# Conv and channel attention on one core: attention products a mix behind their inputs, normalising on GpSimd, batch-norm statistics of the copied mix

**Trace summary.** One profiled execution on the slowest core, in us unless ns is written; L12 is line 12 of the kernel. 1 busy time (PEld: TensorE's weight loads), 2 busy tenths in 40 slices (PEclk: granted clock), 3 DMA queues, 4 the chain that ended last, 5 costly groups with the idle time before them and its releaser, 6 DMA issues.

```text
span 1359.1 us, 25002 instructions
## 1 busy us (share of the span) xinstructions
PE 1218.3 (90%) x8358; PEld 724.3 (53%) x8358; DVE 921.0 (68%) x1940; ACT 582.9 (43%) x1111; POOL 131.8 (10%) x134
## 2 busy tenths in 40 slices
PE   5665999999999888989988599999999997999896
PEld 5663544544444466666665444454444455565554
DVE  4888666666666478788777666666666645767765
ACT  2332233233233566666555123323323346766762
POOL 4000000000000023333333300000000000000000
PEclk9886999999999899999999699999999998999998
DMA  9755444444444314355544374444444400233212
GB/s 162 157 115 206 136 129 122 135 132 123 131 134 112 48 28 138 121 143 143 143 96 96 107 263 129 126 132 131 125 130 134 127 23 1 96 143 142 98 48 96
DMA packets 141542, 163.07 MB, mean 120 GB/s; under 512 B 67536, under 2 KB 133328, under 8 KB 137504
## 3 DMA queue, kind: packets, MB, share of 16 engines
q1 hardware_dynamic: 140400, 161.80, 43.0%
q10 hardware_dynamic: 1072, 0.35, 0.2%
HBM read 135.94 MB, written 26.18 MB: 119 GB/s over the span
## 4 chain that ended last, share of the span: by engine, by line
issue 43%; PE 33%; DVE 19%; ACT 2%; POOL 2%; DMA 1%; DVEq 0%; POOLq 0%; ACTq 0%; SPq 0%
PE ps L638 18%; PE ps L623 3%; PE ps L616 3%; DVE zs L1100 2%; DVE xball L1298 2%; PE ps L693 2%; DVE zs L1204 2%; DVE xball L1352 2%; PE ps L784 2%; PE ps L719 2%; DVE sg L1070 2%; POOL rstd L550 2%; DVE var L1192 2%; DVE xball L1218 1%; DMA xs<-x 1%
## 5 line engine op out<-in xcount | busy, mean ns | idle before, releaser
L909 ACT ACTIVATE zs<-ps 127x448 f32 (+1 forms) x128 | 120.7, 943 | 431.1 <-PE ps L638 431.1
L638 PE MATMUL ps<-xs,tabs 128*128 128x432 f16 (+3 forms) x1344 | 251.5, 343 | 4.1 <-DVE xs L1151 3.2
L638 PE MATMUL ps<-xs,mb 128*128 128x432 f16 (+3 forms) x1344 | 249.7, 342 | 0.0
L1147 DVE CAST xs<-xs 128x448 f16<-128x448 f32 x128 | 50.4, 394 | 213.0 <-ACT xs L903 213.0
L638 PEld LDWEIGHTS ps<-xs,tabs 128*128 128x128 f16 x1344 | 126.7, 98 | 125.7 <-issue 18.5
L638 PEld LDWEIGHTS ps<-xs,mb 128*128 128x128 f16 x1344 | 126.4, 98 | 120.0 <-issue 21.4
L1131 DVE TENSOR_TENSOR xs<-zs,xs 128x448 f16<-128x448 f16 (+1 forms) x128 | 118.7, 927 | 19.4 <-DVE xs L1128 12.0
L784 PE MATMUL ps<-xball,ftb 128*128 128x448 f32 x224 | 109.6, 613 | 15.8 <-DVE ftb L1289 9.4
L1148 DVE TENSOR_REDUCE xsum<-xs 128x448 f32 (+1 forms) x128 | 115.3, 901 | 0.0
L719 PE MATMUL ps<-sg,mixT 128*128 128x448 f32 x224 | 109.6, 571 | 5.0 <-ACT sg L957 4.9
L550 POOL TENSOR_TENSOR rstd<-var,k 128x8 f32<-128x8 f32 x56 | 94.3, 1683 | 167.9 <-DVE var L1195 167.9
(11 more groups left out here) (151 smaller groups left out, 1519.8 us busy)
## 6 DMA issues: line engine op xcount, KB each, us to landing
xball<-x SPq DMA_DIRECT2D x20, 1568.0 KB, 9.3
tabs<-tabm_dram SPq DMA_DIRECT2D x64, 448.0 KB, 3.5
mb<-tabm_dram SPq DMA_DIRECT2D x64, 448.0 KB, 3.8
y<-xball SPq DMA_DIRECT2D x15, 1568.0 KB, 5.8
tabs<-tab_dram SPq DMA_DIRECT2D x64, 168.0 KB
mb<-tab_dram SPq DMA_DIRECT2D x64, 168.0 KB
xs<-x SPq DMA_DIRECT2D x8, 896.0 KB, 6.4
xs<-x SPq DMA_DIRECT2D x8, 672.0 KB, 5.4
```

What stands on the lines that cost most here:

```text
L638: mm = nc.tensor.matmul(bank[:, cols(lo, hi)], tm[j][:, a, o:o + P], x2h[:, j % 2, b, cols(lo + d, hi + d)], start=(n_ == 0), stop=(n_ == ...
L909: nc.scalar.activation(channel(c)[0:VALID, :], ps[0:VALID, 2 + j % 2, 0:COLS], ACT.Copy).then_inc(conv_kept, 1)
```

**Starting point.**

| what | value |
| --- | --- |
| time, median of 3 | 1361.08 us (1360.42 to 1362.41) |
| the profiled execution | 1360.93 us, span 1359.1 us |
| TensorE (PE) busy | 1218.3 us, 90% |
| VectorE (DVE) busy | 921.0 us, 68% |
| ScalarE (ACT) busy | 582.9 us, 43% |
| GpSimd (POOL) busy | 131.8 us, 10% |
| mean granted clock of TensorE | 0.953 |
| squaring of one mix on VectorE (line 1225) | 0.62 us, and 0.14 us to read the accumulator |
| squaring of one mix on ScalarE (line 973) | 0.54 us, and 0.19 us to read the accumulator |

**Computes.**

```python
# x: (32, 64, 56, 56) float32
x1 = layer_norm_over_channels(x) * ln_g + ln_b
x2 = silu(dw3x3(x1))
s  = dw5x5(x2) + dw7x7_dilated2(x2) + dw1x9(x2) + dw7x1(x2)
s  = s * sigmoid(mean_hw(x2) @ w_gate.T)
m  = einsum('oc,bchw->bohw', w_mix, s)
m  = group_norm(m, 8 groups) * gn_g + gn_b          # mean and variance over 8 channels x 56 x 56
x  = x + 0.1 * (s + alpha * silu(m))
# channel attention, 8 heads of 8 channels
q, k, v = split(std_weight(qkv_w) @ x + qkv_b)
attn = softmax(l2n(q) @ l2n(k).T * temperature)     # over the 3136 pixels
out  = x + std_weight(proj_w) @ (attn @ v) + proj_b
```

**Change tried.** The two passes share one program; the parts about `_next` slots act in the first half only.

- The centred slot is no longer normalised by VectorE out of PSUM. ScalarE copies it from PSUM to `zs` after squaring it, and GpSimd multiplies `zs` in place by the power it has just taken. TensorE's next centring into a bank waits for the copy.
- The group norm's sums and squares of the mix (ScalarE's accumulator for the sum; the square on ScalarE for four groups, on VectorE for three) become one `bn_stats` of each copied group on VectorE, one `bn_aggr`, and one small operation that forms the mean square.
- The small attention products and the slots stand at other places in the engines' orders.

```diff
 # GpSimd, one_root(p, slot), after the power
+                    pool.wait_ge(rstd1_ready, n + 1)
+                    pool.wait_ge(zc_ready, n + 1)
+                    z = z_out(p, slot)
+                    scale = rstd1[0:VALID, n % 2, :].rearrange("p (r b) -> p r b", b=2)
+                    nc.gpsimd.tensor_tensor(out=z, in0=z, in1=scale.unsqueeze(3).to_broadcast([VALID, GRP, 2, C]),
+                                            op=ALU.mult).then_inc(z_ready, 1)
...
                         one_root(i - 1, 1)
-                        one_root(i - 1, 2)
                         if i < PAIRS:
                             group_root(h * PAIRS + i)
+                        one_root(i - 1, 2)
 # TensorE
-                            pe.wait_ge(z_ready, (PAIRS + i - 1) * GROUPS + slot - 1)
+                            pe.wait_ge(zc_ready, mo - 1)
...
                     for g in range(GROUPS):
                         if front:
                             transposes(g)
-                        if back and g in (4, 5):
-                            attention(g)
                         if front and g:
                             mix(g - 1)
-                        if g in (2, 4, 6):
+                        if back and g in (1, 2, 3, 4, 6):
+                            attention({1: 0, 2: 2, 3: 4, 4: 5, 6: 8}[g])
+                        if g in (2, 4):
                             centre_next(g // 2 - 1)
-                        if back and g in (1, 2):
-                            attention({1: 0, 2: 2}[g])
-                    if back:
-                        attention(8)
                     if front:
                         mix(GROUPS - 1)
                     if back:
                         attention(9)
+                    centre_next(2)
+                    if back:
                         final(0)
+                    if not front:
                         centre_next(3)
                     if front:
                         pe.wait_ge(gnstat, n + 1)
                         nc.tensor.matmul(gn_ps, gnavg, gst[:, 0:2], start=True, stop=True).then_inc(gn_ready, 1)
+                        centre_next(3)
 # ScalarE
                         nc.scalar.activation(sq[:, mo % 2, :], bank, ACT.Square).then_inc(sq_ready, 1)
+                        nc.scalar.activation(z_out(i - 1, slot).rearrange("p r b c -> p r (b c)"),
+                                             bank[0:VALID, :].rearrange("p (r n) -> p r n", r=GRP), ACT.Copy).then_inc(zc_ready, 1)
...
-                        nc.scalar.activation(mb[:, g * PIX:(g + 1) * PIX], bank, ACT.Copy,
-                                             accum_out=gsum[:, 0, g:g + 1]).then_inc(mix_kept, 1)
-                        if g in SQ_A:
-
-                            nc.scalar.activation(bank, bank, ACT.Square,
-                                                 accum_out=gsum[:, 1, g:g + 1]).then_inc(squared_a, 1)
+                        nc.scalar.activation(mb[:, g * PIX:(g + 1) * PIX], bank, ACT.Copy).then_inc(mix_kept, 1)
 # VectorE
-                    def mix_square(g):
+                    def mix_stats(g):
                         dve.wait_ge(mix_kept, n * GROUPS + g + 1)
-                        bank = ps[:, mix_banks[g % len(mix_banks)], 0:PIX]
-
-                        v.scalar_tensor_tensor(out=bank, in0=bank, scalar=1.0, in1=mb[:, g * PIX:(g + 1) * PIX],
-                                               op0=ALU.mult, op1=ALU.mult,
-                                               accum_out=gsum[:, 1, g:g + 1]).then_inc(squared_v, 1)
+
+                        v.bn_stats(mstat[:, g * 6:(g + 1) * 6], mb[:, g * PIX:(g + 1) * PIX]).then_inc(mstat_ready, 1)
...
                     if back:
                         attention(0)
+                    sums_next(-1)
                     for g in range(GROUPS):
-                        if back and g:
+                        if back and g in (1, 2, 3, 4):
                             attention(g)
                         if front:
                             skip(g)
-                            if g in SQ_SLOT:
-                                mix_square(SQ_SLOT[g])
+                            if g >= 2:
+                                mix_stats(g - 2)
+                        if back and g in (4, 5):
+                            attention(g + 1)
                         if g in (3, 5):
-                            normalise_next(g // 2 - 2)
                             sums_next(g // 2 - 1)
+                    if front:
+                        mix_stats(GROUPS - 2)
                     if back:
                         attention(7)
                     if front:
-                        mix_square(SQ_V[-1])
-                    normalise_next(1)
-                    sums_next(2)
+                        mix_stats(GROUPS - 1)
                     if front:
 
-                        dve.wait_ge(squared_v, (n + 1) * len(SQ_V))
-                        dve.wait_ge(squared_a, (n + 1) * len(SQ_A))
-                        v.tensor_reduce(gst[:, 0:2], gsum[:, :, :], AX_X, ALU.add).then_inc(gnstat, 1)
+                        dve.wait_ge(mstat_ready, (n + 1) * GROUPS)
+                        v.bn_aggr(gst[:, 0:2], mstat[:, :]).then_inc(mstat_merged, 1)
+                        dve.wait_ge(mstat_merged, n + 1)
+                        v.scalar_tensor_tensor(out=gst[:, 1:2], in0=gst[:, 0:1], scalar=gst[:, 0:1], in1=gst[:, 1:2],
+                                               op0=ALU.mult, op1=ALU.add).then_inc(gnstat, 1)
...
                             keep_final(0)
-                        normalise_next(2)
+                        sums_next(2)
...
-                        if g == 1:
+                        if g == 2:
                             sums_next(3)
-                    normalise_next(3)
                     if front:
                         skip_sum(GROUPS - 2)
                     sums_next(4)
                     if front:
                         skip_sum(GROUPS - 1)
-                    for slot in (5, 6):
-                        normalise_next(slot - 1)
-                        sums_next(slot)
+                    sums_next(5)
                     if not front:
-                        normalise_next(GROUPS - 1)
+                        sums_next(6)
```

More of the change, by code:

```diff
@@ L53 @@
 BATCHES = (range(0, 4), range(4, GROUPS))
-SQ_A = (1, 3, 5, 6)
-SQ_V = tuple(g for g in range(GROUPS) if g not in SQ_A)
-SQ_SLOT = {2: 0, 4: 2}
 MIX_BANKS = ((2, 3, 4), (2, 3, 4, 5))
@@ L76, in shape_constants @@
     k[:, K_SUM:K_SUM + P] = same(C)
-    k[:, K_GN:K_GN + P] = same(C // GN_GROUPS) / (C // GN_GROUPS * N)
+    k[:, K_GN:K_GN + P] = same(C // GN_GROUPS) / (C // GN_GROUPS)
     k[:, K_HEAD:K_HEAD + C] = np.where((i[:, None] % C) // (C // HEADS) == np.arange(C)[None] // (C // HEADS),
@@ L188, in conv_attention_kernel @@
         cv = sb("cv", [P, 1])
-        gsum = sb("gsum", [P, 2, GROUPS])
+        mstat = sb("mstat", [P, GROUPS * 6])
         gst = sb("gst", [P, 12])
@@ L228, in conv_attention_kernel @@
         xs_in = [sem(f"xs_in{part}") for part in range(2)]
+        zc_ready = sem("zc_ready")
         var1_ready = sem("var1_ready")
@@ L264, in conv_attention_kernel @@
         mix_kept = sem("mix_kept")
-        squared_a = sem("squared_a")
-        squared_v = sem("squared_v")
+        mstat_ready = sem("mstat_ready")
+        mstat_merged = sem("mstat_merged")
         gnstat = sem("gnstat")
@@ L343, in z_out @@
         def z_out(n, g):
-            return zs[0:VALID, GRP * g:GRP * g + GRP, bass.ds(2 * n, 2), :]
+            b = slice(2 * n, 2 * n + 2) if isinstance(n, int) else bass.ds(2 * n, 2)
+            return zs[0:VALID, GRP * g:GRP * g + GRP, b, :]
         def settle(eng):
@@ L714, in mix @@
                         before = g - len(mix_banks)
[L715 to L718, removed]
+                        if before >= 0:
+                            pe.wait_ge(mix_kept, n * GROUPS + before + 1)
                         nc.tensor.matmul(ps[:, mix_banks[g % len(mix_banks)], 0:PIX], mixT[:, :], sg[:, j % 2, :],
@@ L776, in final @@
                             last_mix = max(g for g in range(GROUPS) if mix_banks[g % len(mix_banks)] == bank)
[L777 to L780, removed]
+                            pe.wait_ge(mix_kept, n * GROUPS + last_mix + 1)
                         if f >= len(fin_banks):
@@ L947, in square_next @@
                         act.wait_ge(ss_ready, m - 1)
-                        nc.scalar.activation(sq[:, mo % 2, :], ps[:, ONE_BANKS[mo % 2], :], ACT.Square).then_inc(sq_ready, 1)
+                        bank = ps[:, ONE_BANKS[mo % 2], :]
+                        nc.scalar.activation(sq[:, mo % 2, :], bank, ACT.Square).then_inc(sq_ready, 1)
+                        nc.scalar.activation(z_out(i - 1, slot).rearrange("p r b c -> p r (b c)"),
+                                             bank[0:VALID, :].rearrange("p (r n) -> p r n", r=GRP), ACT.Copy).then_inc(zc_ready, 1)
```

(7 more changed lines are left out.)

**Estimate beforehand.** TensorE was taken to set the pace, its idle 3.5 us of a 36 us step capping a first-pass step's gain. Terms 12 + 4 - 4 = 12 us off, plus a little for the clock, gave 1348 us, between 1334 and 1363.

**After the run.** Change in run time: +1.9%.

The changed kernel takes 1386.83 us (median of 4 runs, 1383.17 to 1392.18) against 1360.75 us before: 26 us more, ratio 1.0188 with a 95% interval of 1.0156 to 1.0219. Its profiled execution took 1392.18 us with a span of 1390.3 us, of which TensorE was busy 1226.9 us (88%), VectorE 934.3, ScalarE 568.6 and GpSimd 194.0; its mean granted clock was 0.945. It was the longest of the four, 5.35 us above their median, so sums read from its trace can overstate the loss by about as much.

The account below looks back on a forecast made before the run.

Parts of the forecast that it names:

- 12 us off for the first pass: First pass: VectorE's relief and earlier attention products take 1.5 us off a step, 12 us over eight steps.
- 4 us off for its end: End of the first pass: slots 2.8 us apart instead of 3.3 us give back some 4 us over six last slots.
- 4 us on for the second pass: Second pass: 2 us more statistics on VectorE, ahead of softmax and group statistics, cost 0.5 us a step, 4 us.
- two attention products come earlier: First pass, TensorE's order: counted with VectorE's relief and centring waiting for ScalarE's copy, together 1.5 us a step off.
- VectorE's relief: First pass: normalisation leaves VectorE, 5.2 us a step; new statistics add 2 us; VectorE is relieved by 3 us a step.
- the 2 us a step: Statistics on VectorE: seven bn_stats of an estimated 0.6 us replace three squarings and a sum, adding 2 us.
- GpSimd's pace: First-pass slots on GpSimd: product 1.1 us, with the power 2.8 us a slot, 20 us of a 36 us step, no limit.
- The rival that was named: GpSimd's product takes 3 us or more, softmax held 1.5 us in each second-pass step: about 1372 us; slower given 0.20.

**Why the prediction was wrong.**

The prediction was 1348 us, in a range of 1334 to 1363 us, from a sum of 12 us off for the first pass, 4 us off for its end and 4 us on for the second pass. The kernel took 1386.83 us, 26 us more than before. The sign was wrong.

**The cause.** Of three parts that the change joins, one makes the kernel faster and two make it slower by more. Normalising on GpSimd, with the old statistics and TensorE's old order, took 1348.04 us against 1362.77 us before on the same chip, 14.7 us less. Adding the batch norm statistics to that gave 1366.91 us, 18.9 us more; adding TensorE's new order instead gave 1365.9 us, 17.9 us more; with both, the changed kernel, 1386.83 us. The first part includes ScalarE's copy and the new places of operations on VectorE, ScalarE and GpSimd, which no run separates from it.

**The step that failed worst: "two attention products come earlier" was booked as a gain.** With VectorE's relief it was to take 1.5 us off each step of the first pass; in the traces most steps there took 39.2 to 40.0 us instead of 36.7 to 37.6 us. TensorE's new order cost 18 to 20 us, about as much as the statistics, and has the wrong sign. The product of queries and keys was moved ahead of the second centring and of a transposition, to a place where its inputs from VectorE were not ready. TensorE stood 1.63 us in a step; the centring, the transposition, ScalarE's gate of that group and the tanh behind the gate came late. With this product alone put back behind the transposition, tanh started 1.6 us earlier (11.69 us after the copy of the Gram matrix instead of 13.30 us), and seven steps of the first pass took 257.3 us instead of 273.7 us. Before, tanh started after 9.62 us. The other 2.1 us of its delay arise ahead of this product: VectorE scales the queries after 9.48 us instead of 7.39 us, with the product put back as well. The prediction counted the earlier place as a gain without asking what stood between the product's old place and the new one, nor whether its input was there by then.

**VectorE was not relieved.** The prediction took 5.2 us of normalisation off VectorE in each step of the first pass, put 2 us of statistics on, and booked the 3 us left. A step held 30.13 us of VectorE's work before and 29.79 us after, a relief of 0.3 us. The statistics were not the miss: alone in the kernel before they raised a step's work to 32.54 us, about the 2 us that were booked. What was put at nothing is that GpSimd's new product slows VectorE while both run: VectorE's product of 128 x 128 values, on the way to the scaled queries, took 1.13 us instead of 0.29 us, which is 0.84 us of the 2.1 us above, and the seven additions of a constant to 128 x 8 values took 1.9 us together instead of 1.2 us. With GpSimd's product cut to 4 of 64 channels the kernel took 1380.38 us, and a step of the first pass was 1 us shorter.

**The statistics were mis-sized, by where they stand.** The length was estimated well: 0.6 us, and 0.615 us in the trace. The prediction let the 2 us a step vanish in the relief of VectorE in the first pass and put 0.5 us a step against the second. But VectorE's queue is where the softmax's chain passes, and it is the chain, not VectorE's load, that TensorE waits for: at a granted clock of 1.00 a step of the second pass took 27.8 us before and 29.0 us after, 1.2 us more. In the timeline of one step each the softmax comes 0.86 us later, and another 0.36 us are lost up to the group norm's product, ahead of which aggregation and mean square now stand. With the statistics alone in the kernel before, seven steps of the first pass took 10.5 us longer and seven of the second 10.4 us, and the kernel took 1381.7 us.

**What held.** GpSimd's pace was no new limit: its product took 1.115 us on average (estimated 1.1 us), a slot 2.71 us at the end of the pass (estimated 2.8 us). With statistics and TensorE's order put back, a step of the first pass took 35.8 us instead of 37.5 us, and the kernel 1348.04 us. That this is the predicted time is chance: the forecast had the new statistics and the new order in it.

**The end of the first pass.** The 4 us expected there were too many even by the prediction's own numbers: six slots, each 0.5 us shorter, make 3 us, and in the kernel before only the last two intervals are 3.3 us long. In the changed kernel the gain did not come: from the last step's group norm power to the first cast of the next convolution pass it took 53.1 us instead of 51.8 us. With TensorE's old order put back alone it took 49.0 us, and with the old statistics as well 49.3 us, 2.5 us less than before; so it was the order that cost this gain too.

**The rival that was named** joined a slow GpSimd product with a softmax held up by VectorE's queue in the second pass. The second half of it happened, at 0.86 us a step rather than 1.5 us; the first did not. The loss of the first pass stood neither in the forecast nor in the rival.

**What to carry to other kernels.**

Before moving a product "earlier" in an in-order engine, look up when its last input is ready in the trace, and what that engine would have done meanwhile: the work that stood ahead of it was free filling, and behind a wait it becomes part of the chain. Work moved to an engine that is 68% busy is not free when a latency chain passes through that engine's queue: count the operations that end up between two links of the chain, some 0.5 us each here. When a change bundles several parts, a square of kernels with each part in and out shows in few runs whether the losses are one or two.

**What the runs showed of the hardware.**

A product on VectorE with both inputs in SBUF (128 x 128, float32) takes 0.292 us on average before, and 1.13 us in each step where GpSimd's product of 512 elements runs at its side (0.988 us on average over six); with that product cut to 32 elements, 0.319 us. Cutting it gave 1 us a step back. The trace agrees with the Trainium skill, "SBUF — State Buffer", section "Who interferes with whom", by which a VectorE instruction with two SBUF inputs contends with a GpSimd instruction that reads SBUF. The gated skip, which reads PSUM and one SBUF operand, kept its 0.68 us. VectorE's addition of a constant to 128 x 8 values slowed too, from 0.172 us to 0.267 us on average, and is back at 0.171 us with the cut product.

GpSimd's product of 512 elements took 1.04 us at the least and in the median, 1.48 us at the most and 1.115 us on average. That is near the 2.6 cycles an element that the Trainium skill gives for two inputs ("GPSIMD Engine Reference", section 3.1), from which 512 elements at 1.2 GHz are an estimate of 1.11 us.

Behind TensorE's waits its clock sometimes falls. In a step of the changed kernel's first pass, with waits of 1.63 us and 1.76 us, TensorE was busy 3.16 us of the 5 us up to 660 us, and the centring at 660.06 us then took 2.08 us instead of 1.16 us, at a granted clock of 0.50, the lower of the two levels. The step from 585 to 624 us has the same two waits and kept a clock of 1.00; it took 39.2 us, the other 39.9 us. The rows give length, then busy time of TensorE, its weight loads, VectorE, ScalarE and GpSimd with their instructions, granted clock, DMA share and GB/s:

```profile
655.00:660.00 5.00, 3.16 (x20) 1.43 (x18) 4.39 (x13) 2.63 (x7) 1.03 (x1) 0.93 0.00 0
660.00:662.00 2.00, 2.00 (x15) 1.98 (x12) 1.90 (x7) 0.25 (x1) 1.65 (x2) 0.50 0.00 0
```
